# Dealing the last four experts' gathers out behind the scatter groups

**Profiler page.** The page is one execution under the profiler, slowest core; times in us unless marked ns, Lnnn a source line. Parts: engine busy times, 40 slices in busy tenths (PEclk is TensorE's granted clock), DMA queues, the critical chain, the costliest instruction groups (busy, mean ns, idle before and its releaser), DMA issues.

```text
span 299.6 us, 4363 instructions
## 1 busy us (share of the span) xinstructions
PE 252.8 (84%) x1443; PEld 185.4 (62%) x1443; DVE 223.1 (74%) x551; ACT 125.9 (42%) x270; POOL 217.2 (73%) x174
## 2 busy tenths in 40 slices
PE   8998999999999998989199799999999999695000
PEld 5653555445455445437068699999999989595000
DVE  3989999999999999999698777787878544331000
ACT  4665457456746544601200335373643736233000
POOL 2499998987999778982005766878777877686672
PEclk9999999999999999999779999999999999979655
DMA  8084320241035001101301224365463643332332
GB/s 213 33 224 173 85 55 2 70 105 37 0 74 123 14 2 35 35 0 37 105 1 30 53 52 144 37 149 117 82 141 44 152 73 44 34 29 27 35 26 18
DMA packets 20615, 20.29 MB, mean 68 GB/s; under 512 B 2608, under 2 KB 14704, under 8 KB 20592
## 3 DMA queue, kind: packets, MB, share of 16 engines
q1 hardware_dynamic: 13040, 14.56, 17.0%
q0 software_dynamic: 7040, 5.25, 13.8%
q10 hardware_dynamic: 512, 0.19, 0.4%
HBM read 10.75 MB, written 5.05 MB: 53 GB/s over the span
## 4 chain that ended last, share of the span: by engine, by line
PE 51%; POOL 18%; DVE 13%; issue 9%; DMA 4%; ACT 3%; POOLq 1%; ACTq 0%; DVEq 0%
PE psum L1515 11%; PE psum L1330 9%; PE psum L1494 6%; POOL out L1211 6%; POOL ring L1159 6%; PE psum L1496 5%; PE psum L1495 5%; PE psum L1294 4%; DVE ring L506 4%; PE psum L1269 3%; DVE ring L515 2%; DMA out<-ring,sid 2%; PE psum L1473 2%; POOL xn L1100 2%; DMA wdt_s<-in_wdt 2%
## 5 line engine op out<-in xcount | busy, mean ns | idle before, releaser
L1159 POOL TENSOR_TENSOR ring<-ring,cbc 128x1024 f32<-128x1024 f32 x31 | 73.4, 2372 | 9.1 <-PE psum L1330 5.0
L1211 POOL DMA_INDIRECT out<-ring,sid x40 | 63.1, 1578 | 18.6 <-issue 10.1
L515 DVE TENSOR_TENSOR_SCAN ring<-psum,ring 128x1024 f32<-128x1024 f32 x32 | 73.5, 2300 | 0.0
L1199 POOL DMA_INDIRECT ring<-rows,gid x40 | 38.7, 968 | 33.2 <-DVE gid L747 21.9
L1330 PE MATMUL psum<-ring,cst 128*128 128x512 f32 x128 | 60.4, 596 | 2.2 <-POOL ring L1159 2.2
L917 ACT ACTIVATE psum<-psum,nega 128x510 f32<-128x510 f32 x64 | 39.5, 656 | 40.7 <-PE psum L1294 39.6
L1294 PE MATMUL psum<-stack,sel_r 128*128 128x512 f32 x116 | 48.0, 500 | 2.7 <-DVE ring L515 1.9
L1034 ACT ACTIVATE ring<-psum 128x320 f32<-128x320 f32 x64 | 28.0, 438 | 47.9 <-PE psum L1496 47.9
L789 DVE TENSOR_TENSOR ring<-psum,ring 128x320 f32<-128x320 f32 x64 | 31.2, 491 | 22.3 <-ACT ring L1034 17.2
L1494 PE MATMUL psum<-parts,win_p 128*128 128x320 f32 x128 | 41.9, 328 | 6.1 <-DVE ring L789 4.0
L506 DVE TENSOR_TENSOR ring<-psum,bbc 128x512 f32<-128x512 f32 x64 | 41.1, 693 | 0.9 <-PE psum L1293 0.9
(11 more groups left out here) (169 smaller groups left out, 289.4 us busy)
## 6 DMA issues: line engine op xcount, KB each, us to landing
stack<-parts SPq DMA_DIRECT2D x16, 256.0 KB, 3.8
win_s<-in_wg SPq DMA_DIRECT2D x8, 256.0 KB, 3.8
win_s<-in_w SPq DMA_DIRECT2D x8, 256.0 KB, 3.9
w_s<-in_w SPq DMA_DIRECT2D x8, 256.0 KB, 2.9
xt<-in_x SPq DMA_DIRECT2D x4, 256.0 KB, 4.5
out<-xt SPq DMA_DIRECT2D x4, 256.0 KB, 3.5
rows<-xn SPq DMA_DIRECT2D x4, 256.0 KB, 2.4
ring<-rows,gid POOLq DMA_INDIRECT x40, 2.8
```

Of the source, the lines that this page charges most:

```text
L515: v.tensor_tensor_scan(hh[:, s].rearrange("p a b -> p (a b)"), decays(c, vv), uu[:, s].rearrange("p a b -> p (a b)"), 0.0, ALU.mult, ALU.a ...
L1159: g.tensor_tensor(hc[:, s], hh[:, s], cb, ALU.mult).then_inc(s_product, 1)
L1211: g.indirect_dma_start(out=out, out_offset=bass.IndirectOffsetOnAxis(ap=sid[:, b, q:q + 1], axis=0), in_=ye[:, b, q, :], in_offset=None, c ...
```

**Old kernel.**

| what | value |
| --- | --- |
| time, median of 3 runs (lowest to highest) | 301.54 us (301.54 to 302.57) |
| span of the profiled execution | 299.6 us |
| GpSimd busy | 217.2 us (73%) |
| TensorE busy | 252.8 us (84%) |
| gathers, GpSimd, 40 | 38.7 us, 968 ns each |
| scatters, GpSimd, 40 | 63.1 us, 1578 ns each |
| last scatter starts | 292.64 us |

**Reference program.**

```python
expert_inputs = jnp.zeros((FC + 1, DMODEL), x.dtype).at[dispatch].set(h[st])
expert_inputs = expert_inputs[:FC].reshape(NUM_EXPERTS, capacity, DMODEL)   # 8 x 640 x 128
pre = jnp.einsum('ech,edh->ecd', expert_inputs, ff_pre_act_weight)
gate = jnp.einsum('ech,edh->ecd', expert_inputs, gate_weight)
expert_out = jnp.einsum('ecd,ehd->ech', pre * jax.nn.silu(gate), ff_post_act_weight)
updates = eo_flat[dispatch] * kept_w.astype(x.dtype)[:, None]
out = jnp.zeros((T, DMODEL), x.dtype).at[st].add(updates)
x = x + out
```

**Patch.** The gathers of experts 0 to 3 go ahead of the first scatter group, in the order in which they were issued before. The 20 gathers of experts 4 to 7 are issued behind scatter groups 0 to 5: 4, 4, 4, 3, 3 and 2 of them, in order of expert and tile. Groups 6 and 7 have none behind them. An expert's waits stand ahead of its tile 0 alone.

```diff
+DEAL = (4, 4, 4, 3, 3, 2, 0, 0)
...
-            def gathers(e):
+            def gathers(e, tiles=range(NQ)):
                 b = e % LEAD
-                pool.wait_ge(s_gather_ids, e + 1)
-                if e >= LEAD:
-                    pool.wait_ge(s_rows_turned, 2 * (e - LEAD + 1))
-                for q in range(NQ):
+                if 0 in tiles:
+                    pool.wait_ge(s_gather_ids, e + 1)
+                    if e >= LEAD:
+                        pool.wait_ge(s_rows_turned, 2 * (e - LEAD + 1))
+                for q in tiles:
...
-            for e in range(LEAD):
+            for e in range(LEAD + 1):
                 gathers(e)
+            later_rows = range((LEAD + 1) * NQ, E * NQ)
+            dealt = 0
             for e in range(E):
-                if e + LEAD < E:
-                    gathers(e + LEAD)
                 scatters(e)
+
+                for r in later_rows[dealt:dealt + DEAL[e]]:
+                    gathers(r // NQ, range(r % NQ, r % NQ + 1))
+                dealt += DEAL[e]
```

**Estimate beforehand.** GpSimd was taken to bound the end: last gather landed at 271.0, plus 4.5 and 1.3 us gives 276.8, group 6 near 277.1 instead of 273.75, tail unchanged, so +3.4 us: 305.0 us, range 302.6 to 307.6.

**After the run.** New time over old: 1.021, so slower.

The changed kernel takes 308.08 us (median of six runs, 307.27 to 309.99), the kernel before beside it 301.54 us. The ratio is 1.021, with a 95% interval of 1.019 to 1.023: 6.5 us slower. The forecast was 305.0 us, in a range of 302.6 to 307.6; the direction was right, the loss nearly twice as large as forecast, and the time lies outside the range. The span of the profiled execution grew from 299.6 to 306.3 us.

A forecast was written before the change was run, and what follows sets the result against it.

The forecast's parts named there:

- The gaps between groups 4, 5 and 6 are filled, and GpSimd ends its gathers earlier: On GpSimd, gathers fill idle gaps of 2.47 and 2.41 us; gathers and group 5 end about 2.2 us earlier, near 269.2.
- The waits at the earlier turnings are absorbed: At the turnings of experts 5 and 6, smaller waits cost nothing, since GpSimd is behind by then.
- TensorE waits for the last rows, and group 6 for TensorE: Expert 7's last two rows tiles, behind group 5, hold TensorE amid expert 6's down product; group 6 starts near 277.1, not 273.75.
- the sum from the last gather to group 6: Last gather near 268.2, landed at 271.0, first tile weighed at 276.8, group 6 started near 277.1.
- The landing: The last gather, started near 268.2, lands its data 2.8 us later, at 271.0.
- From the turning to the first weighed tile: From TensorE's turning of expert 7's rows to the first weighed tile: 4.5 us as for the expert before, plus 1.3.
- the low clock: TensorE, idle since about 258, starts slowly, with units 1.60 us apart against the usual 0.9: 1.3 us in all.
- From the weighed tile to the scatter: Between the first weighed tile at 276.8 and group 6's first scatter near 277.1: 0.3 us.
- the tail: Behind group 6's start, five scatters, a landing and five scatters stay unchanged in length.
- The other three terms: Last gather's start near 268.2, its landing of 2.8 us, and 0.3 us from weighed tile to group 6's scatter.

**Why the direction was right and the size was not.**

The main cause of the 6.5 us is a circle of waits. The last two gathers of expert 7 were moved behind scatter group 5, the five scatters of expert 5. TensorE turns expert 7's rows before it finishes expert 6's down product, and ScalarE weighs none of that product's tiles for group 6 before it is whole and the first up unit of expert 7 is done. So group 6 now waits for gathers that GpSimd starts only at 267.35 and 268.67: its first scatter stood at 280.19 instead of 273.75, 6.44 us later. With these two gathers put ahead of group 5 and nothing else altered, the kernel took 300.49 us, 1.45 us less than the kernel before beside it; with these two alone moved behind group 5, it took 309.41 us, where the kernel before took 301.94.

- **The gaps between groups 4, 5 and 6 are filled, and GpSimd ends its gathers earlier.** This held. Ahead of group 5, 2.47 us of idle time became 0.30; the two gathers behind group 5 followed after 0.30, and the last gather ended at 269.65 (forecast: about 269.2). The 2.41 us ahead of group 6 were not saved: 10.55 us stand there now.
- **The waits at the earlier turnings are absorbed.** This held: with all of expert 7 behind group 4, TensorE still waited 1.78 and 1.84 us for rows of experts 5 and 6, and the time was below that of the kernel before.
- **TensorE waits for the last rows, and group 6 for TensorE.** This held, and the waits were where they were forecast, at the last two turnings: 10.01 and 1.30 us. The forecast put the turning "before the tiles that group 6 scatters"; two of the five were made ahead of it, by 258.7, and the first of them was weighed only at 279.04, in ScalarE's order. Weighing these two earlier was not tried.
- **The step that failed is the sum from the last gather to group 6**, which put group 6 at 277.1 instead of 280.19. All its terms were too small, and they add up to the 3.09 us that were missing. The last gather started at 268.67, forecast 268.2: 0.47. The landing was taken as 2.8 us, the median of all 40 gathers; TensorE started the turning 3.60 us after the gather's start: 0.80. From the turning to the first weighed tile 4.5 us and 1.3 us for the low clock were forecast, 5.8 in all, and 7.13 measured: 1.33. From the weighed tile to the scatter 0.3 us were forecast, the idle time between two of GpSimd's own instructions, and 0.79 measured: 0.49. With the tail 0.25 us longer, the span grew by 6.7 us.
- **Of these the clock was the largest in this profile, and the least certain.** The forecast took its price from a stretch of up units in the kernel before, behind "4.42 us of idleness". That is ScalarE's idle time; TensorE's own was 3.51 us, and its granted clock was 0.53 from 262.6 to 265.9 and 1.00 behind that:

```profile
262.64 0.63 PE L1494 MATMUL psum<-parts,win_p 128*128 128x320 f32 x1 [3.51 <-DVE ring L789]
```

In the changed kernel TensorE idled 10.01 and 1.30 us, with one matmul between, and was granted 0.50 of its clock, 1.2 GHz, through 5 us of work behind it. In another execution of the same kernel, in a later batch, 0.73 was granted over the same stretch, 5.96 us passed from the turning to the weighed tile, only 0.16 more than forecast, and the time was 306.97 us. With TensorE kept at work by matmuls of zeros it was 4.57 us, almost the 4.5 of the kernel before, and the time 305.89 us. So at least 1.1 us of the 5.3 us lost in that batch were the clock's (1.4 by the stretch from the turning on, as the filling ran a little past the landing), and about 4 (305.89 less 301.70 is 4.2) were not. The Trainium skill says in "TensorE: Matmul & The Clock Gate", Part 1, that the number of slow matmuls after a kernel's start varies from run to run of the same kernel; behind this wait the two profiles show the like, with 5.24 and 4.07 us for the same 24 matmuls.
- **The other three terms missed by the same in both executions**, 1.76 us here and 1.72 us in the later one (the landing alone 0.80 and 0.81). They are the firm part of the miss: without its 1.3 us for the clock the forecast held 2.1 us of loss, where 4.2 were measured with the clock held up, the filling's own 0.36 us in them.
- **The median of a landing was too coarse.** In the trace before, the 20 gathers ahead of the first scatter have a median of 2.6 us, the 20 among the scatters 3.0, and the five of expert 7 3.3, as have the two behind group 5 in the changed kernel. That view would have mended 0.5 of the 0.80 us. It is no rule for late gathers: with all of expert 7 behind group 4, these five had a median of 2.8 us. Whether the scatters ahead of a gather slow it was not tried.

**What to carry to other kernels.**

Before work is moved into an idle gap, look for who waits for it: here a gap of 2.41 us became a wait of 10.55, since TensorE needed the gathers in it before it could finish what the next group scatters. In a queue that both feeds and drains another engine, order the feeding by when it is needed, and fill a gap only with what is needed after the next drain. When a wait is summed along a chain, take each duration from the stretch and the state it will run in: here 24 matmuls behind 10 us of idleness took 4.07 to 5.24 us instead of 2.84, and the median landing of the whole program mixed in 20 gathers of a quiet stretch. Check, too, whose idle time a row shows before it is used as a price.

**What the runs showed of the hardware.**

A gather's instruction on GpSimd lasts 0.94 us in the median and 1.33 at most in the changed kernel, but the data came later: the last gather of expert 7 started 3.6 us before TensorE could use it (268.67 to 272.27), and 3.8 us with the two gathers moved alone (270.07 to 273.90). The Trainium skill says in "Perfetto Trace Analysis", under DMA Instruction — SWDGE (GPSIMD), that the profiled end is when the descriptors are written and not when the data has moved; the trace agrees, with 2.6 us between the two at 268.67.

GpSimd, waiting for ScalarE, started its scatter 0.79 us after the tile had been weighed where that wait set the start of group 6: 279.40 to 280.19 in the changed kernel, 277.15 to 277.94 with the filling. Between its own instructions, with nothing to wait for, it idles 0.30 us.
